# Two issue orders in attention, and the staging around the expert blocks of a fused GRU, differential attention and MoE kernel

## The edit

In attention TensorE issues both halves of a unit's scores ahead of the transposes of an earlier unit, and ScalarE copies the transposed tiles of two units back where it copied those of one unit back. The output projection finishes one column chunk before it starts the next. The experts' products are stored without padding, and the blocks' matmuls use 96 rows in the last part of the hidden width. The one-hot tiles move to another region of SBUF; ScalarE makes every second one, by two operations each (`relu(pair_id - pair_id * |blk - n|)`), and the weights of the first 8 blocks are loaded once the experts of the blocks are known. The first row gathers wait for the tokens alone. The shared rows of three sequences stay in SBUF, in the place of the GRU states no longer needed; those of the first go to DRAM as before. The tail has 16 buffers for `y_d` tiles, with at most 8 loads under way.

```diff
@@ -28,7 +28,7 @@
...
 NB = B * T * TOPK // P + E
-EW = 2 * FFP + D
+EW = 2 * FF + D
 L_INIT = 0.8 - 0.6 * math.exp(-0.3 * 1)
...
@@ -161,7 +162,8 @@
...
         sgl = Carver(at_pm)(2, T)
-        shx = vv
+        kept_x = lambda b: hsT[:, b].rearrange("p k t -> p (k t)").rearrange("p (i d) -> p i d", d=D)
+        hot_now = Carver(at_o + 3 * T)(QT * TOPK, E)
         oT = Pm
@@ -179,9 +181,10 @@
...
         assert cm.at <= top + KD * T
-        cm = Carver(top + KD * T)
+        cm = Carver(top + B * KD * T)
         hot = cm(MT * TOPK, E)
         hot2 = cm(MT * TOPK, E)
+        cm(MT * TOPK * (NB - 2 * E))
         pair_id = cm(MT * TOPK)
@@ -204,26 +207,30 @@
...
         cw = fx(CB, EW)
-        in_block = Carver(phase0)(MT * TOPK, NB)
-        assert MT * TOPK * NB <= CB * EW
-        at_place = Carver(phase0 + CB * EW)(MT * TOPK, P)
-        token_now, yrow_now = cm(UB).bitcast(I32), cm(UB).bitcast(I32)
-        fx = Carver(phase0 + CB * EW)
+        acc = fx(YB, D)
+        at_rest = fx.at
         dr = fx(CB, 2 * RANK)
...
         ysb = fx(YB, D)
-        acc = fx(YB, D)
-        fy = Carver(phase0)
-        yg = fy(YB, TOPK * D)
+        fx = Carver(at_rest)
+        at_place = fx(MT * TOPK, P)
+        in_block = Carver(top + B * KD * T)(MT * TOPK, NB)
+        assert fx.at <= top
+        token_now, yrow_now = cm(UB).bitcast(I32), cm(UB).bitcast(I32)
+        minus_id = cm(MT * TOPK)
+        off = cm(2, NB)
+        low, mid, high = Carver(phase0), Carver(at_rest), Carver(top + B * KD * T)
+        yg = [low(TOPK * D) for _ in range(4)] + [mid(TOPK * D) for _ in range(6)] + [high(TOPK * D) for _ in range(6)]
+        assert low.at <= phase0 + CB * EW and mid.at <= top
         banks = ctx.enter_context(nc.psum_tensor("banks", [P, 8, 512], F32))
...
         comb_d = nc.dram_tensor("comb_d", (E, P, EW), F32, kind="Internal").ap()
-        shx_d = nc.dram_tensor("shx_d", (B, QT, P, D), F32, kind="Internal").ap()
+        shx_d = nc.dram_tensor("shx_d", (QT, P, D), F32, kind="Internal").ap()
         rg_d = nc.dram_tensor("rg_d", (B * T, 2 * RANK), F32, kind="Internal").ap()
...
@@ -309,14 +316,17 @@
...
         IN_PIECE = (slice(0, RANK + FF), slice(RANK + FF, 2 * (RANK + FF)), slice(2 * (RANK + FF), EIN))
-        OUT_PIECE = (slice(0, FFP), slice(FFP, 2 * FFP), slice(2 * FFP, EW))
+        OUT_PIECE = (slice(0, FF), slice(FF, 2 * FF), slice(2 * FF, EW))
         STORED = 3 * 16
-        EX_O = (0, FFP, 2 * FFP, 2 * FFP + D // 2)
+        EX_O = (0, FF, 2 * FF, 2 * FF + D // 2)
 
...
 
+
+        def out_tile(m):
+            return acc[:, m, :] if m < QT else kept_x(m // QT)[:, m % QT, :]
 
@@ -382,14 +392,14 @@
...
             eot_v = eot.rearrange("p (i u) -> p u i", u=CB)
-            shx_r = shx_d.rearrange("b i p d -> (b i) p d")
             for u in range(UE):
                 sp.wait_ge(ex_st[u], STORED * NT + 16)
-            sp.wait_ge(tab_pe, 1)
+            sp.wait_ge(eot_ok, 1)
+            sp.wait_ge(rg_out, 16 * B)
             for u in range(CB):
...
             for m in range(YB):
-                sp.dma_start(acc[:, m, :], shx_r[m]).then_inc(acc_ld[m], 16)
+                sp.dma_start(acc[:, m, :], shx_d[m]).then_inc(acc_ld[m], 16)
             with sp.Fori(0, NB // CB - 1) as it:
@@ -399,10 +409,9 @@
...
             for m in range(MT):
-                if m >= YB:
-                    sp.wait_ge(o_st[m % YB], 16 * (m // YB))
-                    sp.dma_start(acc[:, m % YB, :], shx_r[m]).then_inc(acc_ld[m % YB], 16)
-                sp.dma_start(yg[:, m % YB, :], y_r[m]).then_inc(yg_ld[m % YB], 16)
+                if m >= CB:
+                    sp.wait_ge(*yg_ld(m - CB))
+                sp.dma_start(yg[m], y_r[m]).then_inc(yg_ld(m)[0], 16)
 
...
@@ -492,11 +498,12 @@
...
                 if b == B - 1:
-                    pool.wait_ge(pj_pe, B * NPJ)
+                    pool.wait_ge(x2_pe, B * KD)
                     g.iota(iota_m[:], pattern=[[P, MT]], base=0, channel_multiplier=0, **iz)
...
                     g.iota(pair_id[:], pattern=[[P, MT], [B * T, TOPK]], base=1, channel_multiplier=1, **iz)
+                    g.iota(minus_id[:], pattern=[[-P, MT], [-B * T, TOPK]], base=-1, channel_multiplier=-1, **iz)
                     g.iota(choice[:], pattern=[[B * T, TOPK]], base=0, channel_multiplier=0, **iz)
@@ -507,10 +514,10 @@
...
                     pool.sem_inc(rq_pool, 1)
-                pool.wait_ge(sy_a, b * QT + QT)
-                pool.dma_start(shx_d[b].rearrange("i p d -> p i d"), shx[:]).then_inc(sx_out, 16)
-
-            pool.wait_ge(sx_out, 16 * B)
+                if b == 0:
+                    pool.wait_ge(sy_a, QT)
+                    pool.dma_start(shx_d.rearrange("i p d -> p i d"), vv[:]).then_inc(sx_out, 16)
+
             pool.wait_ge(free_b, 2 * B)
@@ -540,10 +547,11 @@
...
 
-            pool.wait_ge(tab_ok, 1)
+            pool.wait_ge(token_ok, 1)
             pool.wait_ge(rg_out, 16 * B)
...
                 gather(u, token[:, u:u + 1])
+            pool.wait_ge(tab_ok, 1)
             with pool.Fori(0, NB // UB - 1) as it:
@@ -708,10 +716,9 @@
...
                         scores(u, 0)
+                        scores(u, 1)
                     if 2 <= u < NU + 2:
                         turn(u - 2)
-                    if u < NU:
-                        scores(u, 1)
                     if u >= 3:
@@ -740,12 +747,12 @@
...
 
-                for k, c in WO:
-                    if c == 0:
-                        pe.wait_ge(oT_d, b * KD + OT_AT.index(k) + 1)
-                    last = mmul(K[4 + c][:], wT[:, k, 5 * D + c * P:5 * D + (c + 1) * P], oT[:, k, :], start=k == OT_AT[0], stop=k == OT_AT[-1])
-                    if k == OT_AT[-1]:
-                        last.then_inc(x2_pe, 1)
+                for c in range(KD):
+                    for k in range(KD):
+                        if c == 0:
+                            pe.wait_ge(oT_d, b * KD + k + 1)
+                        last = mmul(K[4 + c][:], wT[:, k, 5 * D + c * P:5 * D + (c + 1) * P], oT[:, k, :], start=k == 0, stop=k == KD - 1)
+                    last.then_inc(x2_pe, 1)
                 project(b + 1, 4)
@@ -794,7 +801,7 @@
...
             for n in range(MT * TOPK):
-                pe.wait_ge(hot_ok, n + 1)
+                pe.wait_ge(hot_a if n % 2 else hot_d, n // 2 + 1)
                 last = mmul(K[2][:, 0:NB], at_place[:, n, :], in_block[:, n, :], start=n == 0, stop=n == MT * TOPK - 1)
@@ -817,21 +824,21 @@
...
                     for n in range(2):
-                        for m in range(FFP // P):
-                            last = mmul(K[2 * (u % 2) + n][:, m * P:(m + 1) * P], cw[:, u % CB, n * FFP + m * P:n * FFP + (m + 1) * P],
+                        for m, w in enumerate(FF_ROWS):
+                            last = mmul(K[2 * (u % 2) + n][0:w, m * P:(m + 1) * P], cw[:, u % CB, n * FF + m * P:n * FF + m * P + w],
                                         rT[:, u % 2, n * P:(n + 1) * P], start=True, stop=True)
...
                     pe.wait_ge(bh_d, n1(u))
-                    for m in range(FFP // P):
-                        last = mmul(K[4][:, 0:P], rdT_w[:, m, :], hT[:, u % 2, m * P:(m + 1) * P], start=m == 0, stop=m == FFP // P - 1)
+                    for m, w in enumerate(FF_ROWS):
+                        last = mmul(K[4][:, 0:P], rdT_w[0:w, m, :], hT[0:w, u % 2, m * P:(m + 1) * P], start=m == 0, stop=m == FFP // P - 1)
                     last.then_inc(br_pe, 1)
...
                     pe.wait_ge(by_c, n1(u))
-                    mmul(K[5 + u % 2][:], rdb[:, u % 2, :], cw[:, u % CB, 2 * FFP:EW], start=True, stop=True).then_inc(by_pe, 1)
+                    mmul(K[5 + u % 2][:], rdb[:, u % 2, :], cw[:, u % CB, 2 * FF:EW], start=True, stop=True).then_inc(by_pe, 1)
 
@@ -907,8 +914,8 @@
...
                     d = qT[:, n, :] if n < 8 else kT[:, n - 8, :] if n < 16 else vv[:, n - 16, :]
-                    if b and n == 17:
-                        act.wait_ge(sx_out, b * 16)
+                    if b == 1 and n == 17:
+                        act.wait_ge(sx_out, 16)
                     av(d, K[PJ_BANK[n]][:], ACT.Copy, scale=DH ** -0.5 if n < 8 else 1.0).then_inc(pj_a, 1)
@@ -948,10 +955,10 @@
...
                         exps(u)
+                    if 2 <= u < NU + 2:
+                        pT(u - 2)
                     if u >= 3 and UNITS[u - 3][1] == 3:
                         heads(UNITS[u - 3][0])
-                    if 1 <= u <= NU:
-                        pT(u - 1)
                 keep_projection(b + 1, 0)
@@ -977,10 +984,16 @@
...
                     act.wait_ge(sy_pe, b * QT + i + 1)
-                    cp(shx[:, i, :], K[4 + i][:]).then_inc(sy_a, 1)
+                    cp((kept_x(b) if b else vv)[:, i, :], K[4 + i][:]).then_inc(sy_a, 1)
                 act.sem_inc(free_b, 1)
...
             exp_logits(B - 1)
+
+            act.wait_ge(blocks_known, 1)
+            ac = Chain(act, mark_a)
```

(48 more changed lines are left out.)

## The program it belongs to

```python
# b=4, s=512, dim=512
scores = einsum(q, k) / sqrt(64); attn = softmax(scores + causal)
attn = attn[:, :8] - attn[:, 8:] * lmbda
o = rms_norm(einsum(attn, v)) * (1 - L_INIT)        # per head group
x = x + o @ wo.T
y = causal_conv(x, cond)                            # 4 taps, depthwise
scores = softmax(y @ gate_w.T); tw, ti = top_k(scores, 4); tw = tw / tw.sum()
rg, ru = y @ Rg.T, y @ Ru.T                         # rank 128, for all experts
for e in range(32):                                 # hidden width 352
    g = silu(rg @ Ug[e].T @ Cg[e].T); u = ru @ Uu[e].T @ Cu[e].T
    out += w[:, e] * ((g * u @ Rd.T) @ Ud[e].T @ Cd[e].T)
out += shared_expert(y)                             # hidden width 704
return x + out
```

## Where the time went without the edit

| | us |
|---|---|
| median of 3 runs | 3126.15 (3125.58 to 3127.65) |
| the profiled execution's own time | 3122.21 |
| its span in the trace | 3120.5 |
| TensorE busy | 2813.8 (90%) |
| VectorE busy | 1688.9 (54%) |
| ScalarE busy | 1099.1 (35%) |
| GpSimd busy | 629.2 (20%) |
| moved by DMA | 211.85 MB, mean 68 GB/s |
| mean granted TensorE clock | 0.958 |

### Profiler output for the unedited kernel

One profiled execution on the slowest core, in us unless ns is written; L12 is line 12 of the kernel. 1 busy time (PEld: TensorE's weight loads), 2 busy tenths in 40 slices (PEclk: granted clock), 3 DMA queues, 4 the chain that ended last, 5 costly groups with the idle time before them and its releaser, 6 DMA issues.

```text
span 3120.5 us, 141184 instructions
## 1 busy us (share of the span) xinstructions
PE 2813.8 (90%) x61760; PEld 2094.3 (67%) x61760; DVE 1688.9 (54%) x7242; ACT 1099.1 (35%) x4948; POOL 629.2 (20%) x2387
## 2 busy tenths in 40 slices
PE   8999999999999999999999998998978977599990
PEld 6888888888888888888887644444434443477770
DVE  4666666666666666666666525245253263622226
ACT  3433443444344334444343324133151251144330
POOL 2222222222222222222222100000000010156550
PEclk9999999999999999999999999989999998799995
DMA  3111111111111111111110000000000000388878
GB/s 132 45 34 45 44 36 40 39 43 32 41 42 35 39 39 43 32 41 41 37 34 29 28 1 1 34 1 1 34 1 21 14 1 7 125 314 316 296 257 319
DMA packets 75035, 211.85 MB, mean 68 GB/s; under 512 B 9522, under 2 KB 27986, under 8 KB 71890
## 3 DMA queue, kind: packets, MB, share of 16 engines
q1 hardware_dynamic: 58706, 157.05, 15.0%
q0 software_dynamic: 13440, 41.98, 3.9%
q10 hardware_dynamic: 2304, 4.20, 0.4%
HBM read 146.56 MB, written 56.62 MB: 65 GB/s over the span
## 4 chain that ended last, share of the span: by engine, by line
PE 45%; DVE 29%; ACT 11%; issue 7%; POOL 4%; DMA 4%; POOLq 0%; DVEq 0%; SPq 0%; ACTq 0%
PE banks L562 16%; PE banks L649 8%; DVE arena L1059 5%; ACT arena L868 3%; POOL arena L463 3%; ACT arena L875 3%; DVE arena L1067 3%; DVE arena L1081 3%; PE banks L680 3%; DVE arena L1063 3%; PE banks L821 3%; DVE arena L1070 2%; DVE arena L1074 2%; DVE arena L1068 2%; DMA y_d<-arena 2%
## 5 line engine op out<-in xcount | busy, mean ns | idle before, releaser
L562 PE MATMUL banks<-arena 128*4 128x128 f32 x49152 | 1533.3, 273 | 43.3 <-DVE arena L1072 6.3
L562 PEld LDWEIGHTS banks<-arena 128*4 128x4 f32 x49152 | 1223.6, 87 | 324.4 <-DVE arena L1081 184.8
L1059 DVE STREAM_TRANSPOSE arena<-banks 128x128 f32<-128x128 f32 x512 | 163.5, 319 | 383.1 <-PE banks L562 383.1
L868 ACT ACTIVATE arena<-arena 128x16 f32<-128x16 f32 x512 | 116.3, 227 | 707.5 <-DVE arena L1063 707.5
L568 PE MATMUL banks<-arena 128*32 128x128 f32 (+2 forms) x7208 | 331.9, 296 | 12.2 <-DMA arena<-wih_dram 7.9
L851 ACT ACTIVATE arena<-banks 128x512 f32<-128x512 f32 (+5 forms) x465 | 199.0, 434 | 352.7 <-PE banks L693 101.4
L649 PE MATMUL banks<-arena 128*128 128x512 f32 x640 | 279.0, 593 | 1.4 <-POOL arena L465 1.4
L461 POOL TENSOR_TENSOR arena<-arena 128x8 f32<-128x8 f32 x512 | 108.2, 211 | 629.4 <-ACT arena L868 626.6
L649 PEld LDWEIGHTS banks<-arena 128*128 128x128 f32 x640 | 120.8, 190 | 151.9 <-issue 151.9
L568 PEld LDWEIGHTS banks<-arena 128*32 128x32 f32 x7208 | 210.7, 111 | 14.2 <-issue 12.5
L465 POOL COPY arena<-arena 128x16 f32<-128x16 f32 x512 | 109.7, 214 | 393.6 <-DVE arena L1081 393.6
(11 more groups left out here) (200 smaller groups left out, 3413.8 us busy)
## 6 DMA issues: line engine op xcount, KB each, us to landing
arena<-comb_d SPq DMA_DIRECT2D x96, 640.0 KB, 6.6
arena<-y_d SPq DMA_DIRECT2D x16, 1024.0 KB, 7.6
arena<-experts_dram SPq DMA_DIRECT2D x64, 240.0 KB, 3.4
comb_d<-arena SPq DMA_DIRECT2D x64, 192.0 KB, 2.1
arena<-experts_dram SPq DMA_DIRECT2D x32, 320.0 KB, 3.8
comb_d<-arena SPq DMA_DIRECT2D x32, 256.0 KB, 2.4
arena<-attn_w_dram SPq DMA_DIRECT2D x24, 256.0 KB, 2.7
arena<-x_blocks_dram SPq DMA_DIRECT2D x16, 256.0 KB, 3.9
```

Source lines behind the costliest of these rows:

```text
L562: last = mmul(group(n, j), h[:, u % 2, k // 2, :, 1].rearrange("p (b q) -> p b q", q=2)[:, :, k % 2], grouped(whh[:, k, n * D:(n + 1) * D] ...
L868: av(sig1[:, :, 2], pre1, ACT.Sigmoid).then_inc(A_in, 1)
L1059: v.transpose(turned1[:].rearrange("p f b q -> p f q b"), in_chunks(K[0])).then_inc(turned_1, 1)
```

## Measured

| | before | after |
|---|---|---|
| median, us | 3126.90 (3125.58 to 3131.68) | 3009.74 (3005.43 to 3011.17) |
| profiled execution, us | 3122.21 | 3010.55 |
| span in the trace, us | 3120.5 | 3008.8 |

The median before is now that of four runs.

The account below looks back on a forecast made before the run. Attention was taken as closed by issue order, then VectorE-bound; one-hot tiles ScalarE-bound, the tail DMA-bound. Terms summed to 97 us, of which 90 were taken: 3036 us predicted, range 3010 to 3066.

Parts of the forecast that it names:

- the largest term: Attention: with both scores ahead of the transposes, VectorE becomes the limit; 13 us a sequence, 52 us in all.
- the term for the narrow attention tiles: Attention, narrow units: the new order of scores and transposes saves under 1 us a unit.
- the bound of the tail: Tail: bound by DMA at 329 GB/s; 12 shared tiles of 0.25 MB not reread save 9 us.
- the one-hot tiles: One-hot table: half the marks leave VectorE, ScalarE becomes the limit, and 6 us go.
- the 7 us taken off for caution: Whole sum: 97 us of terms taken as 90, since the attention units may meet another wait.
- The first gather: Ahead of the blocks: gather falls from 7.69 to about 3 us; 6 us saved with the earlier tokens.
- the blocks: Expert blocks: 3% fewer bytes give at most 10 us of their 336; 4 us counted.
- the widest units: Attention at 512 keys: about 1.8 us less for each of the four widest units.
- those of 384 keys: Attention units of 384 keys: 1.1 us less each.
- Output projection: Projection to router: finished chunk by chunk, it frees the convolution earlier; 4 us three times and 8 once, 20 us.
- The opposite outcome that was named: Attention: second scores delay transposes, 0.8 us in each of 64 units; about 3135 us with lower clock; slower 0.03.

## Looking back

### Why the prediction was wrong

The main cause of the 117 us is the pair of issue orders in attention. With both put back and everything else of the change kept, the kernel took 3077.9 us instead of 3009.7: 68 us, more than half. It was named as the largest term, with the right mechanism, but at 52 us. The total was too small by 27 us. The steps of the forecast that failed are the term for the narrow attention tiles (5.6 us counted, 16.9 measured), the bound of the tail (9 counted, 15.9 measured), the clock behind the output projection (no term, 7.7 measured), the one-hot tiles (6 counted, none measured) and the 7 us taken off for caution. The first gather (1.4 us) and the blocks (3.8) also came short. 5.5 of the 27 us are only the distance between the two traced executions and the medians.

- **Attention: mechanism right, size short.** The prediction said that the transposes ahead of the second scores closed a loop, and that with the scores first VectorE would be the limit. The trace shows it: a unit of 512 keys repeats after 4.63 us with VectorE busy nearly throughout, and a tile of 384 keys takes 15.0 us instead of 19.3 or 19.4. By width, added over four sequences: the widest units and the drain behind them lost 30.4 us where 28.8 were counted, those of 384 keys 17.7 where 17.6 were, but the two narrow tiles 16.9 where 5.6 were. That is where the term failed: "under 1 us" for each of 32 narrow units entered the sum as 0.2, and measured 0.5. Part of it is the clock. A tile of 256 keys had taken 19.2 us at a granted clock of 0.50 (1.2 GHz) in one sequence and 15.2 or 15.3 at 0.92 to 0.95 in the others; after the change it took 12.4 to 14.2 at 0.92 to 0.72. Some of the 68 us above is this clock too: with the orders put back this tile ran at 0.50 to 0.54 in all four sequences, 75.1 us together where the kernel before had 65.1. The share of VectorE that the term was built on, 16.36 of 22.80 us, came from a window that reached into the next tile; the tile itself had 14.4 us of work in 19.3, a share of 75% instead of 72%, and the argument stands.
- **Both orders are needed.** With TensorE's order alone put back the kernel took 3077.6 us, as with both back: ScalarE's order by itself gives nothing that can be measured. With ScalarE's alone put back it took 3056.9: TensorE's order by itself gives about 20 us of the 68. ScalarE's copy then waits 1.8 to 2.3 us for transposes that now stand behind two scores.
- **Output projection: right.** 20 us were forecast from projection to router, and 20.4 came, in the parts named (3.9 us in each of three sequences, 8.7 in the last). With the old order put back 20.4 us returned there.
- **The clock behind it: missed.** No term had it. TensorE had waited 4.67 us for the convolution ahead of the second sequence's router, and now waits 0.78 us there. From there to the end of the shared expert the granted clock is 1.00 in three sequences, where it was 0.94 to 0.97, and 7.7 us go. With the projection's order put back the clock there was 0.97 in the same three sequences and 5.3 us returned; with attention's orders put back instead, it stayed at 1.00. The other 2.4 us are not accounted for. The Trainium skill, TensorE: Matmul & The Clock Gate, "What's actually happening", says that the throttled state is the default and that activity releases it. The trace agrees: in the tail, where TensorE does nothing, the granted clock is 0.50 (1.2 GHz), and in these three sequences, where it works on from the projection, 1.00 (2.4 GHz).
- **Tail: bound misread.** It was priced as bytes over DMA's rate, 9 us; 15.9 went. The prediction read a DMA share of 0.87 and 329 GB/s as a full DMA. It had been a ring of 4 buffers: a load of 7.7 us, VectorE's 3.1, a store of 5.5, and only then the next load, which is 16.7 us for four tiles. With loads 8 deep into 16 buffers the middle of the tail moves 421 GB/s, and VectorE, at 0.75 us an operation and 64 of them, is what is left. With the four-buffer pace put back, and the shared rows still kept on chip, the traced tail took 76.4 us, its old length, at only 320 GB/s. The median of five executions was just 8.5 us longer, though, so the ring is worth something between half and all of the 15.9 us, and what the saved bytes are worth by themselves stays open.
- **One-hot tiles: no gain, 6 us forecast.** ScalarE was named as the new limit, with no price for its tile; 6 us less would have asked for under 0.6 us each. It takes 0.77, for two chained operations of 0.36 and 0.47 us that overlap a little; 32 of them are 24.7 us, as much as VectorE had needed for the whole stretch (8 groups of 1.1 and 1.9 us). With a quarter of the tiles on ScalarE the stretch of the sums fell from 23.2 to 20.1 us. The Trainium skill, ScalarE: Activation LUTs, "Rules for kernel authors", has about 0.3 us an activation plus 0.83 ns an element. An estimate from that page is 0.38 us for 96 elements and 0.76 us for the pair. The trace agrees for the first operation (0.36) and for the pace of the pair (0.77); the second, whose scale is a column of SBUF as its bias is, took 0.47.
- **First gather: near.** 4.6 us went to the first block, 6 were forecast; the gather takes 3.3 us instead of 7.7. Before, it ran beside the loads of eight blocks' weights and four tiles of shared rows, at a DMA share of 1.01; now these are issued at the start of the one-hot stretch, and in the 4.9 us ahead of the gather the share is 0.00.
- **Blocks: no change seen.** 4 us were forecast for 5% fewer bytes of weights; 0.2 went between the two traces. Six other traces with the unpadded products had 325 to 332 us, and of the padded ones there is a single trace, so a few microseconds can't be told.
- **The cut for caution was not needed.** The terms added up to 97 us and 90 were taken, for fear of another wait in attention. None came. The opposite outcome that was named, the second scores holding back the transposes and costing 0.8 us a unit, did not occur: the transposes fit beside the maximum.

### What to carry to other kernels

When no engine in a pipelined stage is full, write down the loop that closes it through the fixed issue orders of all engines, and compare its length with the busiest engine's work per unit. Two orders may have to change together: here one alone gave 20 us, the other nothing, both 68. A DMA share near 0.9 over a stage with few buffers (0.98 in its middle here) does not prove a bandwidth limit: follow load, compute and store round the ring first.

### What was not expected of the hardware

- The same orders in attention ran at either clock level. With both put back, the tile of 256 keys took 18.4 to 19.2 us at a granted clock of 0.50 to 0.54 in all four sequences, where the kernel before had 15.2 or 15.3 at 0.92 to 0.95 in three of them. What decides between the two was not tried.
- In the middle of the tail the DMA share was 0.98 with 4 buffers, at 367 GB/s, and 1.02 with 16, at 421 GB/s; a share near 1 did not mean the highest rate. Why the same share moved fewer bytes was not tried; before the change the shared rows were read there too.

Busy time by stretch of the tail before:

```profile
3060.00:3100.00 40.00, 0.00 (x0) 0.00 (x0) 29.48 (x40) 0.00 (x0) 0.00 (x0) 0.50 0.98 367
```

And its chain of waits, with the ring of load and store:

```profile
3072.41 7.67 DMA arena<-y_d
...
3083.32 5.45 DMA out_dram<-arena
...
3089.15 7.29 DMA arena<-y_d
```
